# Constant products in TensorE's idle stretches, moved maxima and expert splits, and another end of the tile loop

## Chip, cores and metric

The kernel runs on one core of one Trainium2 chip. The metric is the device time of one execution in microseconds; the lower the better. A core has five engines with queues of their own: TensorE (products, transposes), VectorE, ScalarE, GpSimd (POOL in the rows), and SyncE (SP), which here only issues transfers.

## What is computed

Four batches of 512 rows of 512 numbers pass through two layers with residuals. The first is an "expert" in SmoothQuant int8 arithmetic, once per batch; the second is a mixture of 8 experts with the best 2 per row.

```python
def _smooth_quant_linear(x, w):
    amax_x = max|x| over rows;  amax_w = max|w| over outputs
    s = maximum(sqrt(maximum(amax_x, EPS) / maximum(amax_w, EPS)), EPS)
    xs = x / s;  ws = w * s
    x_scale = maximum(max|xs| per row, EPS) / 127;  w_scale likewise per output
    x_q = clip(round(xs / x_scale), -127, 127);  w_q = clip(round(ws / w_scale), -127, 127)
    return x_q @ w_q.T * x_scale * w_scale.T

def _expert_forward(xe, guw, dw):
    gate, up = split(_smooth_quant_linear(xe, guw), 2)
    return _smooth_quant_linear(silu(gate) * up, dw)

x = x + tanh(g_xattn) * _expert_forward(layernorm(x), fside, ctx)      # per batch
scores = layernorm(x) @ Wg.T;  the best 2 of 8 experts, softmax over the two
y = sum over the two: w * ((silu(xn @ W1[e].T) * (xn @ W2[e].T)) @ W3[e].T)
x = x + tanh(g_ffn) * y
```

## The kernel before

**First part: rounds.** `B` is 4 batches, `T` 4 tiles of 128 rows. Every engine has its own program, an order written out by hand, with the same loop `for r in range(B + 2)`, rounds 0 to 5. In round `r` the engines do the start of the first quantized layer of batch `r` (normalize, transpose, column maxima, smoothing factors), the rest of that layer and the start of the second for batch `r - 1`, and the rest of the second layer, the residual, the second normalization and the router scores for batch `r - 2`. A function called with a batch outside 0 to 3 does nothing. The order of the calls in the loops is the order of the queues.

Names that matter: on VectorE `first_weight_max` (L530, `aw`) and `second_weight_max` (L617, `ac`) take the largest absolute weight of each column; `first_stats` (L518) and `first_norm` (L542) normalize a batch; `first_row_scale` (L574) and `first_weight_scale` (L587) get the quantization scales from maxima; `first_gate` (L602) and `first_out` (L610) make `a`, the silu times up of the first layer; `second_col_max` (L627) its column maxima; `second_out` (L680) evacuates the second layer. On GpSimd L407 scales the weights, L429 adds the residual, and L393, L399 and L413 take roots as powers. On ScalarE L912 and L974 scale transposed data, L926 and L942 quantize, `first_silu` is L965, `second_scale` L974. On TensorE fp32 transposes (L1161, L1192, L1244, L1290) turn what the others read, L1219 and L1277 are the quantized products, and L1298 the router's products of 8 columns.

**Expert splits.** The experts' fp32 weights are split into two fp16 parts: `split_high_piece` on ScalarE (L899) writes `w_hi`, `split_low_piece` on VectorE (L505) writes the rest to `w_lo`, each in two pieces per expert. `load_w` on SP's queue brings the fp32 weights into a staging area. Experts 0, 1, 2 and 5 share one staging area, the others use places that are free for a while (`own_stage`). `SPLITS` is the order of the splits, and the semaphores `whi_s` and `wlo_s` count them. Before, expert 0 is split high at the end of round 0 and low in round 1, expert 1 high in round 4 and low in round 5.

**Second part: tiles.** After the last round VectorE sorts the rows to experts (routing), and 39 tiles of 128 gathered rows are computed: `up` (24 products of 352 columns, L1367), `turn_h` (3 transposes, L1375), `down` (9 products of 512 columns, L1384). GpSimd gathers the rows of later tiles and adds finished ones to the output, ScalarE and VectorE split the activations into two fp16 parts between the products. TensorE's program has the first tiles written out (`PEELED` = 3 turns of `XG` = 3 tiles), then a hardware loop over turns, then the remaining tiles. `expert(t)` reads the tile's expert number into a register. TensorE's turns are

```python
            for j in range(1, XG + 1):
                t = i * XG + j
                up(t, expert(t), j % XG, i + j // XG)
                down(t - 1, expert(t - 1))
                turn_h(t)
```

## Time and profile before

| | us |
|---|---|
| median of 3 runs | 484.75 (482.78 to 486.15) |
| profiled execution, its own time | 483.79 |
| its span, first to last instruction | 482.0 |
| TensorE busy | 365.1 |
| VectorE busy | 257.2 |
| ScalarE busy | 227.1 |
| GpSimd busy | 185.0 |

The mean granted clock of TensorE is 0.88 of full speed. The busy shares are averages over two unlike parts: up to 197 us the rounds, then the routing, and from 234 us the tiles. So the profile is read by stretches, and in each stretch the question is whose wait ends last. In the rows below PE is TensorE, PEld its weight loads, DVE VectorE, ACT ScalarE, POOL GpSimd.

### The profile page before, as it was taken

Reading aid. Unit: us, or ns where it says so; the run is one execution under the profiler, and the core shown is the slowest. Engines: PE = TensorE matmul, PEld = TensorE weight load, DVE = VectorE, ACT = ScalarE, POOL = GpSimd, SP = SyncE. Lnnn points to the kernel's source line nnn. Section 1 sums busy time; section 2 is a strip of 40 time slices with the busy share of each in tenths; the row PEclk is TensorE's granted clock in tenths of the full one; section 3 lists DMA queues with packets and bytes.
Section 4 is the critical chain, followed back from the end, with each engine's and each line's share of the span. In section 5 each row is a group of like instructions: output and inputs, shape, how many; then the busy total and the mean of one; then the engine's idle time right before and its main releaser. Section 6 shows DMA issues by size and latency. Waiting matters only on the chain.

```text
span 482.0 us, 7683 instructions
## 1 busy us (share of the span) xinstructions
PE 365.1 (76%) x2197; PEld 245.4 (51%) x2206; DVE 257.2 (53%) x483; ACT 227.1 (47%) x378; POOL 185.0 (38%) x200
## 2 busy tenths in 40 slices
PE   0634586958859655413998699999999999999992
PEld 0532474944845534401564365555655655655660
DVE  4569888898875585498766332222222322322210
ACT  1285397497498777415356233333333333333221
POOL 2320345255265232017055444444444444444222
PEclk9759779799798875555999899999999999999998
DMA  7764546864512955947766668777778777778733
GB/s 263 308 269 152 208 176 211 344 241 148 203 44 88 347 220 193 376 161 143 83 87 128 109 110 136 130 128 131 130 126 135 125 130 133 126 129 132 116 45 44
DMA packets 60646, 78.42 MB, mean 163 GB/s; under 512 B 43665, under 2 KB 43665, under 8 KB 56657
## 3 DMA queue, kind: packets, MB, share of 16 engines
q1 hardware_dynamic: 47904, 48.13, 35.1%
q0 software_dynamic: 8736, 20.45, 25.2%
q10 hardware_dynamic: 3984, 9.57, 5.2%
q8 instruction: 12, 0.20, 0.2%
q14 instruction: 10, 0.07, 0.0%
HBM read 49.04 MB, written 18.87 MB: 141 GB/s over the span
## 4 chain that ended last, share of the span: by engine, by line
PE 51%; DVE 17%; ACT 8%; issue 7%; DMA 7%; POOL 7%; SPq 0%; POOLq 0%; ACTq 0%; DVEq 0%
PE pH L1367 27%; PE pY L1384 14%; POOL w_hi L429 3%; DVE w_lo L505 3%; DMA w_stage<-wexp 2%; PE pB L1375 2%; ACT w_lo L1043 2%; DMA xn<-xn_rows,turn_ix 2%; PE pY L1298 2%; PE pB L1161 2%; DVE x_st L518 1%; POOL w_lo L421 1%; DMA x_in<-x_t 1%; ACT xn L926 1%; DVE ws_max L587 1%
## 5 line engine op out<-in xcount | busy, mean ns | idle before, releaser
L1367 PE MATMUL pH<-w_hi,a 128*128 x416 | 100.9, 322 | 17.6 <-DMA a<-first_space 10.7
L1384 PE MATMUL pY<-w_hi,first_space 128*128 x234 | 76.0, 379 | 2.8 <-DVE first_space L858 2.8
L853 DVE SCALAR_TENSOR_TENSOR first_space<-pH,first_space 128x352 f32<-128x352 f32 x39 | 20.4, 524 | 99.9 <-ACT first_space L1111 99.9
L1111 ACT ACTIVATE first_space<-pH 128x352 f32<-128x352 f32 x39 | 18.1, 464 | 111.7 <-PE pH L1367 108.0
L1367 PE MATMUL pH<-w_lo,a 128*128 x208 | 66.9, 322 | 0.0
L464 POOL DMA_INDIRECT rows<-x_in,turn_ix x33 | 56.7, 1718 | 18.3 <-issue 18.3
L1367 PEld LDWEIGHTS pH<-w_hi,a 128*128 128x128 f16 x416 | 41.7, 100 | 42.5 <-issue 21.1
L858 DVE TENSOR_TENSOR first_space<-pB,first_space 128x384 f16<-128x384 f32 x39 | 21.8, 558 | 52.8 <-ACT first_space L1115 52.8
L1367 PE MATMUL pH<-w_hi,xn 128*128 x208 | 48.7, 313 | 0.3 <-issue 0.3
L1121 ACT ACTIVATE x_in<-pY,y_tmp 128x512 f32<-128x512 f32 x39 | 26.8, 687 | 40.4 <-PE pY L1384 40.2
L1384 PE MATMUL pY<-w_lo,first_space 128*128 x117 | 44.3, 379 | 0.0
L468 POOL COPY turn_ix<-y_tmp 128x2 uint32 (+1 forms) x34 | 8.2, 241 | 93.1 <-DMA rows<-x_in,turn_ix 46.1
L460 POOL DMA_INDIRECT xn<-xn_rows,turn_ix x33 | 33.7, 1020 | 10.1 <-issue 10.1
L1384 PEld LDWEIGHTS pY<-w_hi,first_space 128*128 128x128 f16 x234 | 22.9, 98 | 28.2 <-issue 3.4
L1161 PE MATMUL pA<-ident,xn 128*128 128x128 f32 x64 | 13.9, 379 | 26.9 <-ACT xn L926 15.2
L1367 PE MATMUL pH<-w_lo,xn 128*128 x104 | 32.5, 313 | 0.0
L429 POOL TENSOR_TENSOR w_hi<-w_hi,y_tmp 128x512 f32<-128x512 f32 x16 | 19.9, 1276 | 27.8 <-DVE y_tmp L680 27.8
L1367 PEld LDWEIGHTS pH<-w_lo,a 128*128 128x128 f16 x208 | 20.8, 100 | 10.4
L1367 PEld LDWEIGHTS pH<-w_hi,xn 128*128 128x128 f16 x208 | 20.3, 98 | 11.0 <-issue 0.6
L1161 PEld LDWEIGHTS pA<-ident,xn 128*128 128x128 f32 x64 | 11.4, 199 | 28.4 <-ACT xn L926 16.4
L1106 ACT ACTIVATE first_space<-xn 128x512 f16<-128x512 f32 x26 | 16.2, 623 | 18.9 <-DMA xn<-xn_rows,y_tmp 14.5
L505 DVE SCALAR_TENSOR_TENSOR w_lo<-w_stage,w_hi 128x2176 f16<-128x2176 f32 x10 | 23.9, 2415 | 1.4 <-POOL r_shift L438 1.4
(205 smaller groups left out, 729.2 us busy)
## 6 DMA issues: line engine op xcount, KB each, us to landing
w_stage<-wexp SPq DMA_DIRECT2D x10, 1088.0 KB, 8.2
w_hi<-w_turned SPq DMA_DIRECT2D x4, 1024.0 KB, 6.0
w_hi<-w_t SPq DMA_DIRECT2D x4, 1024.0 KB, 5.7
w_hi<-x_t SPq DMA_DIRECT2D x4, 1024.0 KB, 8.4
rows<-w_hi ACTq DMA_DIRECT2D x4, 1024.0 KB, 5.7
x_in<-x_t SPq DMA_DIRECT2D x3, 1024.0 KB, 7.6
xn_rows<-w_lo ACTq DMA_DIRECT2D x3, 1024.0 KB, 12.7
w_lo<-wexp SPq DMA_DIRECT2D x2, 1088.0 KB, 8.2
```

Of the source, the lines that this page charges most:

```text
L429: g.tensor_tensor(x_res[:, t, :], x_res[:, t, :], y_tmp[:, t % 2, :], ALU.add).then_inc(s["res_s"], 1)
L460: g.indirect_dma_start(out=xg[:, j, :], out_offset=None, in_=xn2_rows, in_offset=bass.IndirectOffsetOnAxis(ap=ids, axis=0)).then_inc(gathe ...
L464: g.indirect_dma_start(out=rows, out_offset=bass.IndirectOffsetOnAxis(ap=ids, axis=0), in_=y_out[:, j, :], in_offset=None, compute_op=ALU. ...
L505: v.scalar_tensor_tensor(out=piece(w_lo, e, n), in0=stage_of(e)[n], scalar=WSCALE, in1=piece(w_hi, e, n), op0=ALU.mult, op1=ALU.subtract). ...
L853: v.scalar_tensor_tensor(out=h[:, 0:H], in0=pH[1][:, 0:H], scalar=1.0 / WSCALE, in1=gate_s[:, :], op0=ALU.mult, op1=ALU.mult).then_inc(s[" ...
L858: v.tensor_tensor(h_lo[:, :, :].rearrange("p k m -> p (k m)"), pB[0][:, 0:HP], h_hi[:, :, :].rearrange("p k m -> p (k m)"), ALU.subtract). ...
L1106: act.activation(x_parts[j][:, 0:D], xg[:, j, :], ACT.Copy).then_inc(s["x_hi_s"], 1)
L1111: act.activation(gate_s[:, :], pH[0][:, 0:H], ACT.Silu, scale=1.0 / WSCALE).then_inc(s["gate_s_s"], 1)
L1121: act.activation(y_out[:, j, :], pY[0][:, :], ACT.Copy, scale=slot_w[:, bass.ds(t, 1)]).then_inc(s["y_ready"], 1)
L1161: last = pe.transpose(out[:, t * P:(t + 1) * P], src[:, t, k * P:(k + 1) * P], ident[:, :])
L1367: last = pe.matmul(pH[part][:, 0:H], xT[j][:, half + k, :], weights(ws, e, lo, lo + H), start=(k == 0 and m == 0), stop=(k == KD - 1 and m ...
L1384: last = pe.matmul(pY[0][:, :], hs[:, k, :], weights(ws, e, lo, lo + D), start=(k == 0 and m == 0), stop=(k == KH - 1 and m == 2))
```

## The change

TensorE gets `keep_clock(bank, n)`: `n` products of two constant tiles, `ones` times `before` (bf16, 128 x 512 columns), into a bank of PSUM that is free at that point; nobody reads the result. They stand at 12 places: before the first transposes of round 0 (30), around the broadcasts and scaled rows of each round (14, 7 and 8 in round 1, 4 and 5 in rounds 2 to 4), before the transposes of `a` in round 1 (16), around `second_broadcast` in rounds 1 and 4 (3 and 5), between the router's transposes in rounds 2 to 4 (3), twice in round 5 (10 and 32) and before tile 0 (32). In rounds 1 to 4 a wait for `s2bc_s` stands ahead of them.

VectorE: `second_weight_max(0)` moves from round 0 to round 1, `first_weight_max(1)` within round 1 to a place ahead of `first_stats`; the low split of expert 0 moves from round 1 to two places in round 4; that of expert 1 is divided, with one piece at the start of round 5. ScalarE: the high splits of experts 0 and 1 move from the ends of rounds 0 and 4 into rounds 1 and 2. Expert 1 gets its own staging area in `w_lo`, and SP issues `load_w(2)` before `load_w(3)`. TensorE's turn begins with `down` and ends with the next tile's `up`; the sequence of its instructions is the same.

```diff
-        wl_own = {3: [s["wl0_3"], s["wl1_3"]], ...
+        wl_own = {1: [s["wl0_1"], s["wl1_1"]], 3: [s["wl0_3"], s["wl1_3"]], ...
-        own_stage = {3: [w_lo[:, 4, :].bitcast(F32), w_hi[:, 5, :].bitcast(F32)],
+        own_stage = {1: [w_lo[:, 3, :].bitcast(F32), w_lo[:, 4, :].bitcast(F32)],
+                     3: [w_lo[:, 4, :].bitcast(F32), w_hi[:, 5, :].bitcast(F32)],
-        STAGED_THERE = {4: 3, 5: 3, 7: 4, 6: 7}
+        STAGED_THERE = {3: 1, 4: 3, 5: 3, 7: 4, 6: 7}
             if e == 3:
                 eng.wait_ge(s["a_s"], T * B)
+                eng.wait_ge(s["wlo_s"], split_no(1, 1))
+            load_w(sp, 2)
             load_w(sp, 3)
-            load_w(sp, 2)
...
             for r in range(B + 2):                                   # VectorE
+                if r == B + 1:
+                    split_low_piece(1, 0)
                 second_a_scale(r - 2)
                 second_c_scale(r - 2)
                 first_row_scale(r - 1)
                 first_weight_scale(r - 1)
+                if r == 1:
+                    second_weight_max(0)
+                    first_weight_max(1)
+                if r == B:
+                    split_low_piece(0, 0)
+                if r == B + 1:
+                    split_low_piece(1, 1)
                 first_stats(r)
                 if r < 2:
                     first_norm(r, range(T))
-                if r == 1:
-                    split_low(0)
-                if r == B + 1:
-                    split_low(1)
...
-                first_weight_max(r)
+                if r != 1:
+                    first_weight_max(r)
...
                 first_gate(r - 1, 1)
+                if r == B:
+                    split_low_piece(0, 1)
                 first_out(r - 1, 0)
...
                 if r == 0:
                     first_smooth(0)
-                second_weight_max(r)
+                else:
+                    second_weight_max(r)
...
                 second_rows(r - 2, 3)                                # ScalarE
-                if r == B:
+                if r == 1:
+                    split_high(0)
+                if r == 2:
                     split_high(1)
                 second_scale(r - 1)
                 second_broadcast(r - 1)
                 first_scale_x(r, range(KD))
                 first_broadcast(r)
-                if r == 0:
-                    split_high(0)
...
+            def keep_clock(bank, n):                                 # TensorE
+                for _ in range(n):
+                    pe.matmul(bank[:, :], ones[:, :], before[:, :].rearrange("p (a m) -> p a m", a=1).to_broadcast([P, T, P]),
+                              start=True, stop=True)
...
+                if r == 0:
+                    keep_clock(pB[0], 30)
                 if r == 2:
                     pe.wait_ge(s["wg_in_s"], 16)
+                if 0 < r <= B:
+                    wait(pe, "s2bc_s", r - 1)
+                    keep_clock(pY[1], 14 if r == 1 else 4)
                 first_broadcast(r - 1)
+                if 0 < r <= B:
+                    keep_clock(pY[1], 7 if r == 1 else 5)
                 first_scaled_rows(r - 1)
+                if r == 1:
+                    keep_clock(pY[1], 8)
+                if r == B + 1:
+                    keep_clock(pA[0], 10)
...
                 first_product(r - 1, 2)
+                if r == B + 1:
+                    keep_clock(pA[0], 32)
...
                 first_product(r - 1, 3)
+                if 2 <= r <= B:
+                    wait(pe, "y_s", T * (r - 2) + 2)
+                    keep_clock(pY[1], 3)
...
                 router_product(r - 2, 0)
+                if r == 1:
+                    keep_clock(pB[0], 16)
...
+                if r in (1, B):
+                    keep_clock(pY[0] if r == 1 else pA[0], 3)
                 second_broadcast(r - 1)
+                if r in (1, B):
+                    keep_clock(pY[0] if r == 1 else pA[0], 5)
                 second_scaled_rows(r - 1)
...
+            keep_clock(pB[0], 32)
             pe.wait_ge(s["te_s"], 1)
...
+            up(1, expert(1), 1, 0)
             def turn(i):
                 for j in range(1, XG + 1):
                     t = i * XG + j
-                    up(t, expert(t), j % XG, i + j // XG)
                     down(t - 1, expert(t - 1))
                     turn_h(t)
+                    up(t + 1, expert(t + 1), (j + 1) % XG, i + (j + 1) // XG)
...
-            turns = (NT - 1) // XG
+            turns = (NT - 2) // XG
```

## Rows read from the trace of the kernel before

**Rows 1.** Chain that ended last, in the tile loop: start, us, what.

```profile
283.64 3.58 PE pH L1367 x24
...
289.49 3.58 PE pH L1367 x24
...
331.85 3.75 PE pH L1367 x24
...
350.00 3.75 PE pH L1367 x24
```

**Rows 2.** Instructions in time: start, us, engine, line, operation, out<-in, xcount [idle before <-releaser].

```profile
231.04 1.34 PE L1398 MATMUL pY<-second_space,x_in 128*128 128x78 f16 x32
...
343.69 0.10 PEld L1367 LDWEIGHTS pH<-w_hi,a 128*128 128x128 f16 x1 [0.16 <-issue]
...
350.00 0.10 PEld L1367 LDWEIGHTS pH<-w_hi,a 128*128 128x128 f16 x1 [0.52 <-issue]
```

**Rows 3.** Instructions in time, rounds 0 and 1.

```profile
21.33 4.94 POOL L407 TENSOR_TENSOR w_hi<-w_hi,first_space 128x512 f32<-128x512 f32 x4 [3.52 <-ACT first_space L919]
...
24.99 2.02 ACT L899 ACTIVATE w_hi<-w_stage 128x2176 f16<-128x2176 f32 x1 [3.74 <-DMA w_stage<-wexp]
...
29.42 2.44 DVE L518 BATCH_NORM_STATS2 x_st<-x_in 128x6 f32<-128x512 f32 x4
...
32.21 1.52 ACT L942 ACTIVATE w_hi<-w_hi,round_col,w_rq 128x512 f32<-128x512 f32 x2
...
32.56 1.01 POOL L393 TENSOR_TENSOR x_rstd<-x_var,minus_half 128x4 f32<-128x4 f32 x1 [6.29 <-DVE x_var L524]
...
36.00 1.92 DVE L542 TENSOR_SCALAR xn<-x_in,x_mv,x_rstd 128x512 f32<-128x512 f32 x4 [3.51 <-PE pH L1161]
...
37.83 4.75 DVE L505 SCALAR_TENSOR_TENSOR w_lo<-w_stage,w_hi 128x2176 f16<-128x2176 f32 x2
...
39.31 0.81 PE L1219 MATMUL pA<-wqT,first_space 128*128 128x512 bf16 x3 [1.26 <-ACT wqT L951]
...
45.11 0.41 DVE L602 TENSOR_TENSOR first_space<-pA,first_space 128x256 f32<-128x256 f32 x1
...
53.66 1.27 ACT L974 ACTIVATE w_hi<-pB,is 128x512 f32<-128x512 f32 x2 [5.49 <-DVE is L649]
```

**Rows 4.** Instructions in time: transposes and products at either clock.

```profile
32.39 1.97 PE L1161 MATMUL pA<-ident,xn 128*128 128x128 f32 x8 [7.89 <-ACT xn L926]
...
35.72 1.09 PE L1161 MATMUL pA<-ident,w_hi 128*128 128x128 f32 x8
...
109.30 1.70 PE L1277 MATMUL pB<-second_space 128*128 128x512 bf16 x4
```

**Rows 5.** Instructions in time, rounds 2 and 4.

```profile
61.43 0.69 DVE L574 TENSOR_REDUCE xs_max<-pA 128x1 f32<-128x512 f32 x1 [0.60 <-PE pA L1192]
...
91.60 1.27 ACT L974 ACTIVATE w_hi<-pB,is 128x512 f32<-128x512 f32 x2 [4.49 <-DVE is L649]
...
144.70 0.75 DVE L680 SCALAR_TENSOR_TENSOR y_tmp<-pY,a_sc,first_space 128x512 f32<-128x512 f32 x1 [1.91 <-PE pY L1277]
...
156.85 0.48 DVE L610 SCALAR_TENSOR_TENSOR a<-pA,x_sc,w_hi 128x256 f32<-128x256 f32 x1 [2.85 <-ACT w_hi L965]
```

**Rows 6.** Instructions in time: router's narrow products of round 3, and round 5.

```profile
91.07 2.82 PE L1298 MATMUL pY<-wgT,w_lo 128*128 128x8 f32 x24
...
166.49 0.69 DVE L656 TENSOR_REDUCE as_max<-pB 128x2 f32<-128x512 f32 x1 [2.59 <-PE pB L1244]
...
185.75 1.97 PE L1290 MATMUL pB<-ident,w_lo 128*128 128x128 f32 x8 [8.46 <-ACT w_lo L1043]
...
190.16 6.84 PE L1298 MATMUL pY<-wgT,w_lo 128*128 128x8 f32 x32
```

**Rows 7.** Chain that ended last, at the start of the tiles.

```profile
227.89 4.67 DVE w_lo L505 x2
```

**Rows 8.** TensorE by stretch: from:to, us, busy (instructions), clock, DMA share, GB/s.

```profile
87.00:88.00 1.00, 1.00 (x6) 0.50 1.05 412
```

More of the change, by code:

```diff
@@ L214, in build_program @@
             r_stats r_aggr r_var_s r_rstd_s r_turn_s r_shift_s xn2_s xn2_turn xn2T_s router score_s x_out_s xn2_out_s gate_t_s
-            wl0 wl1 wl0_3 wl1_3 wl0_4 wl1_4 wl0_6 wl1_6 wl0_7 wl1_7 whi_s wlo_s
+            wl0 wl1 wl0_1 wl1_1 wl0_3 wl1_3 wl0_4 wl1_4 wl0_6 wl1_6 wl0_7 wl1_7 whi_s wlo_s
             rt exp_s used_s prefix table idx_s te_s table_free
@@ L219, in build_program @@
         wl = [s["wl0"], s["wl1"]]
-        wl_own = {3: [s["wl0_3"], s["wl1_3"]], 4: [s["wl0_4"], s["wl1_4"]], 6: [s["wl0_6"], s["wl1_6"]], 7: [s["wl0_7"], s["wl1_7"]]}
+        wl_own = {1: [s["wl0_1"], s["wl1_1"]], 3: [s["wl0_3"], s["wl1_3"]], 4: [s["wl0_4"], s["wl1_4"]], 6: [s["wl0_6"], s["wl1_6"]], 7: [s["wl0_7"], s["wl1_7"]]}
         xT_s = [s["xT0"], s["xT1"], s["xT2"]]
@@ L896, in split_high_piece @@
                     act.wait_ge(wl[n], 16 * (SHARED.index(e) + 1))
-                if e in STAGED_THERE and e != 4:
+                if e in STAGED_THERE and e not in (3, 4):
                     act.wait_ge(s["wlo_s"], split_no(STAGED_THERE[e], 1 if e == 5 else 0))
@@ L1415, in _ @@
             for t in range(turns * XG + 1, NT):
-                up(t, expert(t), t % XG, t // XG)
                 down(t - 1, expert(t - 1))
                 turn_h(t)
+                if t + 1 < NT:
+                    up(t + 1, expert(t + 1), (t + 1) % XG, (t + 1) // XG)
             down(NT - 1, expert(NT - 1))
```

## Prediction

> **What bounds the kernel now.** I read the profile in this order: the stretches of 10 us, to see who is busy where; the chain of waits that ended last; then the instructions in order of time for rounds 0 to 5 and for the start of the tile loop; last, TensorE's granted clock in stretches of 1 us. Two halves come out. Up to about 197 us six rounds overlap the two quantized layers of neighbouring batches, and from 234 us one tile of experts follows the next.
>
> In the tile loop TensorE sets the time. A tile without a loop end takes 289.49 - 283.64 = 5.85 us, three tiles with one loop end take 350.00 - 331.85 = 18.15 us, so a trip costs 18.15 - 3 x 5.85 = 0.60 us more than its work [rows 1]. In the weight loads the place is seen: after `turn_h` the next load ordinarily comes after 0.16 us of idle time, at the loop's end after 0.52 us [rows 2].
>
> In the rounds VectorE and ScalarE set the time, with TensorE between them. In round 1 VectorE is the last: its first `first_gate` starts at 45.11 us, directly behind the split of expert 0 (4.75 us, to 42.58) and the weight maximum `aw` with its two small operations (45.11 - 42.58 = 2.53 us), while the products it needs began at 39.31 us [rows 3]. TensorE's clock matters where VectorE or ScalarE wait for transposes: eight fp32 transposes take 1.97 us at half clock (1.2 GHz) and 1.09 us at full clock (2.4 GHz) [rows 4].
>
> **Rounds 0 and 1.** Three things leave VectorE's and ScalarE's way: `second_weight_max(0)` goes behind the scales, `split_high(0)` leaves the end of round 0 (two of 2.02 us [rows 3]), and `split_low(0)` leaves round 1. What then is late? POOL's scaling of the weights ends at 21.33 + 4.94 = 26.27 us as before [rows 3]. The last maximum over 128x1024 behind it is half of `aw`'s 128x2048, about 1.2 us, and two small operations bring the weight scale to 27.9. VectorE now does `second_weight_max(0)` (half of 2.53, say 1.4) and `first_weight_max(1)` (2.5), to 31.9; statistics and small operations took 36.00 - 3.51 - 29.42 = 3.07 us, to 35.0; POOL's power 1.01 with its hand-overs, to 36.1; four norms 1.92, to 38.1 with the hand-over [rows 3]. That is when `first_gate` can start. The products are no obstacle: ScalarE needed 39.31 - 32.21 = 7.1 us from its first quantized weights to them; it can now begin at 27.9, so they begin near 35.0 [rows 3]. Gain 45.1 - 38.1 = 7.0 us. At full clock the transposes ahead of `second_col_max` give 0.7 of their 0.88 us more. Together 7.7.
>
> `split_high(0)` now stands between `first_silu(0, 3)` and `second_scale(0)`, where ScalarE is idle for 5.49 us; it needs 4.04 [rows 3]. It costs nothing; without that gap it would cost 4. `split_high(1)` stands at the same place of round 2, 4.49 us idle [rows 5]: nothing, but with only 0.45 to spare. Expert 1 gets its own staging, so SP waits for nothing new until `load_w(3)`, which now waits for the second half of expert 1's low split, in round 5. Queued behind it on SP are only the store of `xn2` and loads 5 and 4, which wait for the end of round 5 anyway, and expert 3's own split comes behind that end too. Nothing; if that cover were gone, the 8 us of a load.
>
> **The constant products.** There are 30 + 53 + 36 + 8 + 42 + 32 = 201, of 512 columns. One costs 0.43 us at half clock (1.70 for four [rows 4]) and 0.22 at full clock (three in 0.81, of which the last shows its latency [rows 3]). The 30 of round 0 start once the constants are set, near 2.7 us: they end at 15.5 if all run at half clock, at 9.2 at full clock, near 12 with half of the stretch cold. VectorE takes the column maxima only behind its 128x2048 maximum, near 14: nothing. The 14 and 7 of round 1 (3.0 and 1.5 us) lie under VectorE's maxima, POOL's power and ScalarE's scaling; the 16 (3.5 us) lie between the last product (35.0 + 3.5) and the last of `a` (38.1 + 3.6): 42.0 against 41.7. Nothing, at full clock.
>
> **Rounds 2 to 4.** VectorE waits 0.60 us for cold transposes ahead of the row maxima of round 2 [rows 5], and a maximum takes it 0.69 us where cold transposes for it take half of 1.97; warm, the last of the four maxima comes 1.2 us earlier, of which POOL's scaling leaves about 0.9 to what follows, and 0.6 come at the round's end: 1.5 together. Rounds 3 and 4 are nearly full on VectorE: 0.3 each. In the other direction `split_low_piece(0, 0)` (half of 4.75) starts in round 4 where VectorE was free, 144.70 - 1.91 = 142.79, and ends at 145.2, where `second_out` could start at 144.70 and POOL's residual hangs on it [rows 5]: 0.5 lost. The second piece goes into the 2.85 us that VectorE waits for the first silu [rows 5]. Sum 1.5 + 0.3 + 0.3 - 0.5 = 1.6. Bounds: 4 if every cold stretch goes, -2 if the nine products of each round run at half clock ahead of the transposes.
>
> **Round 5.** `split_low_piece(1, 0)` (2.4) falls into 2.59 us of waiting [rows 6]. The ten products (2.2 us) lie under the maxima and quantizations of `a`. In the chain from the scaled rows to `cscbc` the transposes are half as long; ScalarE's own work hides most of it: 1.1. The 32 products (7.0 us) lie in the 8.46 us in which TensorE waited for the normalized rows [rows 6], and the router finds full clock: its 32 narrow products took 6.84 us cold, 24 took 2.82 warm, which is 3.8 for 32 [rows 6]: 3.1 less, plus 0.7 in the last transposes. Together 4.9. Nothing hides this: the routing waits for the scores.
>
> **Start of the experts.** With 32 products before it `up(0)` runs at full clock and saves some 2.4 us. But VectorE is in the split of expert 4 from 227.89 to 232.56, and only behind it comes tile 0 [rows 7]. Value 0; if the order were looser, up to 1.5.
>
> **TensorE's loop.** The order of the instructions stays `up(t+1)`, `down(t)`, `turn_h(t+1)`; only the loop's end moves from behind `turn_h` to behind `up`. There the sequencer has time: it hands over a pair of load and product every 0.042 us (32 in 1.34 [rows 2]), so 24 pairs in 1.0 of the 3.58 us that they run [rows 1]. The loop's end lies under that, and `down` behind it waits for `h_lo`, which is there earlier. If that cover is gone, the end costs what it does now. Eight loop ends, each between 0.36 (0.52 - 0.16) and 0.60 (the period): I take 0.41, near the directly seen one, since the reads of the expert's number stay: 3.3 us. Bounds 2.9 and 4.8; 0 if it isn't hidden.
>
> **The sum**: 7.7 + 1.6 + 4.9 + 0 + 3.3 = 17.5 us. The profiled execution took 483.8, so 466.3; the median of the runs is 1.0 above it, so about 467.
>
> **Rivals.**
> 1. The clock doesn't hold. At 87 to 88 us TensorE is busy all the time, with transposes, and the clock is at half [rows 8]. If that happens in spite of the added products, the 1.6 become 0, the router keeps 1.1 of its 4.9, and products ahead of transposes cost up to 2: 473 to 478. For it: that row. Against: the row at 35.72 is full clock after transposes alone [rows 4], and in round 3 the narrow products ran warm [rows 6]. Chance 0.13. The Trainium skill ("TensorE: Matmul & The Clock Gate", Part 4) says that full clock doesn't engage for transpose mode; by that the transposes would all stay slow, about 4 us of the sum would go, and it would be near 471. The row at 35.72, eight transposes in 1.09 us, disagrees.
> 2. The loop's end isn't hidden behind `up` but shows ahead of `down`: 3.3 less, 470.6. For it: the end's length is seen only where little work was queued. Against: the rate of hand-over. Chance 0.07.
> 3. The moves don't shorten round 1, because something I took as ready (the transposed `c`, the second batch's `x` and weights, ScalarE's gap) comes late: up to 7 less, 474. Against: `first_gate` follows directly upon the two blocks. Chance 0.06.
> 4. Slower, by one mechanism: the constant products never raise the clock and stand in the way at 0.43 us each. The 30 and 14 with 16 cold transposes between them end at 25.2 and bring POOL's scaling from 21.33 to 26.5, 5 late; the 16 of round 1 cost 3.7, rounds 2 to 4 another 4, the 32 of round 5 take 13.8 in a gap of 8.46, 5.3; with about 2 in smaller ones 20 us lost, against 7.0 + 3.3 that need no clock: 493.5, near 494 on the median's scale. It decides from 10 us of lost time on, so from about half of that. Against: at 32.39 TensorE began cold after 7.89 us of idle time, and at 35.72 it was warm [rows 4]. Chance 0.04.
>
> **How the numbers follow.** The forecast, 461 to 472, has 0.70. The range to 475 takes in rivals 2 and 3 and half of the first; the lower end is 467 less 1.5 (loop), 2.4 (rounds), 1.5 (experts) and some rounding. About 0.8 lies inside. One per cent is 4.8 us, about what a measurement of this kernel can tell from no change: faster by more than that, below 479.9, 0.91, which is the forecast with most of rivals 1 to 3; within it 0.05 (two of them together); slower 0.04.
>
> **What would show it.** The first `first_gate` near 38 us (right: 37 to 39.5; wrong: over 42). `split_high` on ScalarE ending ahead of `is2` in rounds 1 and 2. The granted clock at full from round 1 on and through the router's last 32 products, which take under 4.2 us. `second_out` of round 4 behind a piece of the split, by about 0.5. `up(0)` at full clock, with tile 0 on VectorE still directly behind a split. In the loop, three tiles in 17.6 to 17.8 us, no 0.52 us ahead of `up` and none ahead of `down`. The prediction is wrong in its main part if the first `first_gate` doesn't come at least 5 us earlier, or the router's products stay above 6 us.

## The result and the profile after

| | before | after |
|---|---|---|
| median, us | 484.94 (482.78 to 486.15, 4 runs) | 471.26 (467.44 to 473.40, 4 runs) |
| profiled execution, its own time | 483.79 | 473.40 |
| its span | 482.0 | 471.7 |
| TensorE busy | 365.1 | 399.8 |

The ratio after to before is 0.9714, 95% interval 0.9642 to 0.9786: 13.7 us less by the medians, in the range of 461 to 475 and 4.3 us above the forecast of 467. The profiled execution is the slowest of the four of after; its 10.4 us (483.79 - 473.40) are what the trace can account for. The same kernel on another chip had a median of 472.43.

The page of the kernel after, its busy times and its slices of 1/40 of the span (11.8 us each):

```profile
PE 399.8 (85%) x2398; PEld 251.0 (53%) x2407; DVE 257.6 (55%) x483; ACT 225.7 (48%) x378; POOL 185.8 (39%) x200
...
PEclk9989989999889895569799799999999999999998
```

TensorE is 34.7 us busier. The added products take 53.9 us (three groups on line 1317, of 22.2, 19.2 and 12.5), so its other work got 19 us shorter. The granted clock is near full through most of the rounds, with one deep dip, to 5, 5 and 6, in the 16th to 18th slice, some 177 to 212 us.

The kernel after in order of time, rounds 0 and 1 (start, us, engine, line, operation, xcount, idle time before and what ended it):

```profile
2.70 8.88 PE L1317 MATMUL pB<-before,ones 128*128 128x512 bf16 x30 [2.70 <-POOL trash_id L386]
...
21.57 1.29 DVE L576 TENSOR_REDUCE xs_max<-pA 128x1 f32<-128x512 f32 x2 [3.28 <-PE pA L1203]
...
27.82 0.18 DVE L595 RECIPROCAL w_rq<-w_sc 128x4 f32<-128x4 f32 x1
...
32.02 2.44 DVE L520 BATCH_NORM_STATS2 x_st<-x_in 128x6 f32<-128x512 f32 x4
...
35.13 0.81 PE L1230 MATMUL pA<-wqT,first_space 128*128 128x512 bf16 x3 [1.26 <-ACT wqT L962]
...
36.21 1.91 DVE L544 TENSOR_SCALAR xn<-x_in,x_mv,x_rstd 128x512 f32<-128x512 f32 x4 [1.12 <-POOL x_rstd L395]
...
38.04 0.42 DVE L604 TENSOR_TENSOR first_space<-pA,first_space 128x256 f32<-128x256 f32 x1
...
41.01 3.91 ACT L910 ACTIVATE w_hi<-w_stage 128x2176 f16<-128x2176 f32 x2
...
45.84 1.26 ACT L985 ACTIVATE w_hi<-pB,is 128x512 f32<-128x512 f32 x2 [0.92 <-DVE is L651]
```

These answer to [rows 3]. The weight scale is ready at 27.8 (forecast 27.9), statistics start at 32.0 (31.9), the products at 35.1 (35.0), the norms at 36.2 (36.1), and `first_gate` at 38.04 instead of 45.11 (38.1). `split_high(0)`, ScalarE's two at 41.01, ends at 44.92, and ScalarE then waits 0.92 us for what releases `second_scale(0)`: no cost.

The same view, from the end of round 5 to the first tiles:

```profile
175.13 1.36 PE L1301 MATMUL pB<-ident,w_lo 128*128 128x128 f32 x8 [1.47 <-ACT w_lo L1054]
177.82 1.86 PE L1301 MATMUL pB<-ident,w_lo 128*128 128x128 f32 x8 [1.33 <-ACT w_lo L1062]
179.47 6.83 PE L1309 MATMUL pY<-wgT,w_lo 128*128 128x8 f32 x32
...
218.08 1.34 PE L1439 MATMUL pY<-second_space,x_in 128*128 128x78 f16 x32
219.95 2.42 DVE L507 SCALAR_TENSOR_TENSOR w_lo<-w_lo,w_hi 128x2176 f16<-128x2176 f32 x1
222.28 0.52 DVE L864 SCALAR_TENSOR_TENSOR first_space<-pH,first_space 128x352 f32<-128x352 f32 x1
222.86 0.90 PE L1415 MATMUL pB<-ident,first_space 128*128 128x128 f32 x3 [3.43 <-DVE first_space L864]
...
230.69 0.52 DVE L864 SCALAR_TENSOR_TENSOR first_space<-pH,first_space 128x352 f32<-128x352 f32 x1 [2.82 <-ACT first_space L1122]
```

The router's 32 products took 6.83 us, as before [rows 6]: TensorE had waited 1.47 us between the added products and the first transposes, and 1.33 us between the two groups of transposes. At 222.28 tile 0 follows directly on the split of expert 4, as in [rows 7]; TensorE had waited 3.43 us for it, and tile 1 came 230.69 - 222.28 = 8.41 us later. TensorE by stretch (from:to, us, busy, clock, DMA share, GB/s) shows the clock there:

```profile
177.00:178.00 1.00, 0.18 (x2) 0.96 0.00 0
178.00:179.00 1.00, 1.00 (x6) 0.50 0.87 328
...
219.40:222.80 3.40, 0.02 (x1) 0.93 0.19 64
222.80:224.00 1.20, 1.14 (x5) 0.50 0.00 0
224.00:228.00 4.00, 4.00 (x15) 0.50 0.34 66
```

Both drops, to 1.2 GHz, follow on a time in which TensorE waited. That isn't the only kind. At the end of round 4 the same view, from a finer division, has the clock fall at 154.0 in full work:

```profile
153.50:154.00 0.50, 0.50 (x5) 1.00 0.93 373
154.00:154.50 0.50, 0.50 (x4) 0.52 1.11 463
154.50:155.00 0.50, 0.50 (x3) 0.50 1.06 442
```

TensorE had been at transposes and the narrow products of `router_product` since 149.59, with three of `keep_clock` behind them, and the five products of `keep_clock` that begin at 154.01 ran at half clock, in 2.31 us. There they stood in the way: the transposes of `second_scaled_rows` (L1255) could begin only behind them, and VectorE waited for these transposes.

```profile
152.74 0.17 DVE L647 TENSOR_SCALAR s_col<-s_raw 128x2 f32<-128x2 f32 x1 [0.81 <-POOL s_raw L415]
...
154.01 2.31 PE L1317 MATMUL pA<-before,ones 128*128 128x512 bf16 x5
...
156.11 1.69 PE L1255 MATMUL pB<-ident,w_hi 128*128 128x128 f32 x8
157.21 1.32 DVE L658 TENSOR_REDUCE as_max<-pB 128x2 f32<-128x512 f32 x2 [1.36 <-PE pB L1255]
```

From `s_col` to these transposes it is 156.11 - 152.74 = 3.37 us; in the kernel before it was 165.34 - 163.13 = 2.21.

The chain that ended last, in the tile loop of the kernel after:

```profile
353.08 3.65 PE pH L1407 x24
...
370.85 3.70 PE pH L1407 x24
```

Three tiles take 17.77 us instead of 18.15 [rows 1]: 0.38 less for each loop end. In the weight loads the largest gap in this stretch is now 0.21 us, and the 0.52 of [rows 2] is gone.

A table of how far the kernel after is ahead of the one before, by what both traces show, says where the 10.3 us of span come from. The end of the statistics is taken where GpSimd starts the power behind them (`r_rstd`):

| point | before | after | ahead |
|---|---|---|---|
| first `first_gate` | 45.11 | 38.04 | 7.1 |
| statistics' end, rounds 2, 3, 4 | 78.91, 116.08, 152.16 | 69.86, 105.80, 141.78 | 9.1, 10.3, 10.4 |
| the same, round 5 | 183.55 | 172.93 | 10.6 |
| router scores copied | 197.04 | 186.35 | 10.7 |
| tile 0's first step on VectorE | 232.47 | 222.28 | 10.2 |
| `up` of tile 7 | 277.79 | 269.87 | 7.9 |
| last `up` | 464.63 | 453.78 | 10.9 |
| end of the span | 482.0 | 471.7 | 10.3 |

### The profile page after: what moved, and what is told of

It reads as the page before. It is cut to its first block, busy times and chain, and to the rows that moved or that the text cites. A ratio compares the mean times of both kernels' runs of the same rounds, so it can differ in the third digit from the quotient of the medians.

```text
span 471.7 us, 8104 instructions
## 1 busy us (share of the span) xinstructions
PE 399.8 (85%) x2398; PEld 251.0 (53%) x2407; DVE 257.6 (55%) x483; ACT 225.7 (48%) x378; POOL 185.8 (39%) x200
## 3 DMA queue, kind: packets, MB, share of 16 engines
q1 hardware_dynamic: 47904, 48.13, 36.2%
## 4 chain that ended last, share of the span: by engine, by line
PE 52%; DVE 17%; ACT 11%; issue 7%; DMA 7%; POOL 6%; POOLq 0%; ACTq 0%; SPq 0%; DVEq 0%
PE pH L1407 28%; PE pY L1424 14%; POOL w_hi L431 3%; DMA rows<-x_in,turn_ix 3%; PE pY L1309 2%; PE pB L1415 2%; ACT w_lo L1054 2%; DVE ax L552 2%; DVE w_lo L507 2%; ACT w_hi L923 2%; DVE xs_max L576 1%; DVE x_st L520 1%; DMA x_in<-x_t 1%; ACT xn L937 1%; DMA rows<-x_in,y_tmp 1%
## 5 line engine op out<-in xcount | busy, mean ns | idle before, releaser
L466 POOL DMA_INDIRECT rows<-x_in,turn_ix x33 | 54.6, 1654 | 17.8 <-issue 17.8
L470 POOL COPY turn_ix<-y_tmp 128x2 uint32 (+1 forms) x34 | 9.7, 284 | 93.6 <-ACT x_in L1132 46.8
L1407 PEld LDWEIGHTS pH<-w_lo,a 128*128 128x128 f16 x208 | 20.9, 101 | 10.6
L1317 PE MATMUL pB<-before,ones 128*128 128x512 bf16 x78 | 22.2, 454 | 2.7 <-POOL trash_id L386 2.7
L409 POOL TENSOR_TENSOR w_hi<-w_hi,first_space 128x512 f32<-128x512 f32 x16 | 19.8, 1269 | 8.9 <-ACT first_space L930 8.9
L1415 PE MATMUL pB<-ident,first_space 128*128 128x128 f32 x117 | 19.6, 277 | 3.7 <-DVE first_space L864 3.7
## 6 DMA issues: line engine op xcount, KB each, us to landing
xn_rows<-w_lo ACTq DMA_DIRECT2D x3, 1024.0 KB, 13.7
```

The lines of the kernel that those rows point to most:

```text
L409: g.tensor_tensor(w_in[:, t, :], w_in[:, t, :], s_bc[:, :], ALU.mult).then_inc(s["ws_s"], 1)
L466: g.indirect_dma_start(out=rows, out_offset=bass.IndirectOffsetOnAxis(ap=ids, axis=0), in_=y_out[:, j, :], in_offset=None, compute_op=ALU. ...
L1317: pe.matmul(bank[:, :], ones[:, :], before[:, :].rearrange("p (a m) -> p a m", a=1).to_broadcast([P, T, P]), start=True, stop=True)
L1407: last = pe.matmul(pH[part][:, 0:H], xT[j][:, half + k, :], weights(ws, e, lo, lo + H), start=(k == 0 and m == 0), stop=(k == KD - 1 and m ...
L1415: last = pe.transpose(pB[0][:, k * P:(k + 1) * P], h[:, k * P:(k + 1) * P], ident[:, :])
```

## The experiments

Each ratio is to the kernel before on the same chip, and kernels run on different chips are better compared by these ratios than by their medians. The questions: which part of the change carries the time; what the missing 3.2 us of the router are; where the 2.3 us between tile 0 and the loop went.

**The products alone left out.**

```diff
 def keep_clock(bank, n):
-    for _ in range(n):
+    for _ in range(0):
```

> The changed kernel with every constant product taken out; the moved maxima and splits and the moved loop end stay. The theory (part of what the products give in the rounds is given back: in the profiled execution the router ran at half clock anyway, and up(1) fell to half clock and lost about 2.6 us): the moves give 7.1 us, the loop's end 3.0, the second piece of a split in round 4 takes 0.5, so about 9.5 us under the kernel before, ratio near 0.980; the products together are then worth 3 to 4 us of the median. Rival (the products are worth what was forecast, and something else failed): ratio near 0.979 as well, but with up(1) at half clock here too. Rival (the products as a whole give nothing or cost time): ratio at or under 0.971.

Median 476.67 (474.94 to 480.51, 6 runs), ratio 0.9871 (0.9828 to 0.9914): moves and loop together give some 6 us, less than the 9.5 expected here. The products give the rest: 5.4 us by the medians (476.67 - 471.26), 7.6 by the ratios (0.9871 against 0.9714). Its trace is ahead of before by 5.9 us at the first gate (39.21), 7.2 in round 3, and only 4.3 in round 5 (179.22) and at the scores (192.71). In round 1 cold transposes cost 1.2 us that the forecast had not priced: the row maxima wait for them, and the weight scale is ready at 28.99 instead of 27.82.

The 2.9 us between round 3 and round 5 are not simply the price of the low splits. In round 4 some 1.1 us go, with `second_out` at 138.22 directly behind a piece of the split. But 2.0 us go behind it, at a small operation of GpSimd:

```profile
146.81 2.42 DVE L507 SCALAR_TENSOR_TENSOR w_lo<-w_stage,w_hi 128x2176 f16<-128x2176 f32 x1
147.09 2.19 POOL L440 TENSOR_TENSOR r_shift<-r_turn,r_rstd 128x4 f32<-128x4 f32 x1
```

It began 0.28 us behind the start of VectorE's split and ended with it, and ScalarE's second normalization waited. Otherwise it takes 0.20 us: in the kernel after it ran at 142.88, ahead of the split at 143.11. Ten traces here have this split there; in eight `r_shift` began first and took 0.20, in two (this one and the wider round 1 below) the split began first and it took 2.19. So up to 2 us of what separates the traces with and without products come from this order, which moves by tenths of a us, and not from TensorE's clock itself.

**The loop's end alone, in the kernel before.**

```diff
+            up(1, expert(1), 1, 0)
...
-                    up(t, expert(t), j % XG, i + j // XG)
                     down(t - 1, expert(t - 1))
                     turn_h(t)
+                    up(t + 1, expert(t + 1), (j + 1) % XG, i + (j + 1) // XG)
```

> The kernel before with the loop's end moved behind up, and nothing else. Theory: three tiles with a loop end go from 18.15 to 17.77 us, eight times 0.38, so 3.0 us less, ratio 0.994. Rival (the 3 us in the changed kernel come from other states of the buffers and not from the place of the loop's end): three tiles stay at 18.1 and the ratio at 1.000.

Median 482.73 (480.51 to 484.18, 12 runs), ratio 0.9965 (0.9936 to 0.9993), 0.3 to 3.1 us. In its trace the last `up` comes at 461.81 instead of 464.63, 2.8 us earlier, with everything up to tile 0 within 0.3 us of before. Tile 7 is 0.4 us ahead already, so 2.4 us are the loop's: its three tiles take 17.82 instead of 18.15 us, but one early tile in it started 0.7 us late. The loop term stands.

**The products alone, in the kernel before**: the 12 places of `keep_clock` with their waits, none of the moves, the old loop end.

```diff
+                if r == 0:
+                    keep_clock(pB[0], 30)
...
+                if 0 < r <= B:
+                    wait(pe, "s2bc_s", r - 1)
+                    keep_clock(pY[1], 14 if r == 1 else 4)
                 first_broadcast(r - 1)
...
+            keep_clock(pB[0], 32)
             pe.wait_ge(s["te_s"], 1)
```

> The kernel before with all 201 constant products, and neither the moved maxima and splits nor the moved loop end. Theory (the gains add, as in the forecast): the products alone give 3 to 6 us, most of it in rounds 1, 2 and 5, ratio 0.990. Rival (the products need the moves, since in the old order the 14, 7 and 16 end where VectorE is busy with the split for 4.7 us and the clock falls again): 1 to 2 us, ratio 0.997.

Median 484.94 (479.37 to 490.44, 12 runs), ratio 0.9996 (0.9963 to 1.003). By the median the products are worth nothing on the old order, against 5 to 8 us on the new one. The trace is that of the fastest of the twelve runs (479.37) and is 4.4 us ahead of before at the end, through the router: its 32 products took 4.07 us, and the scores come 4.6 us earlier. So it can't show why the median stands still, but it shows where gains are lost in rounds 0 and 1, in order of time:

```profile
20.78 1.09 PE L1192 MATMUL pA<-ident,w_hi 128*128 128x128 f32 x8 [0.59 <-ACT w_hi L912]
...
22.26 1.22 DVE L617 TENSOR_REDUCE ac<-w_lo 128x2 f32<-128x1024 f32 x1 [4.08 <-DMA w_lo<-c_turned]
...
23.93 1.27 DVE L574 TENSOR_REDUCE xs_max<-pA 128x1 f32<-128x512 f32 x2
...
28.92 2.02 ACT L899 ACTIVATE w_hi<-w_stage 128x2176 f16<-128x2176 f32 x1 [2.00 <-DMA w_stage<-wexp]
...
33.67 1.97 PE L1161 MATMUL pA<-ident,xn 128*128 128x128 f32 x8 [9.19 <-ACT xn L926]
...
46.57 0.41 DVE L602 TENSOR_TENSOR first_space<-pA,first_space 128x256 f32<-128x256 f32 x1
```

First, the transposes at 20.78 are at full clock, yet VectorE reads them at 23.93 only: `second_weight_max(0)`, in the old order ahead of that, waits for the load of `c_turned` to 22.26. In the kernel after this maximum has been moved away and VectorE starts at 21.57. Second, `split_high(0)` at the end of round 0 waits 2.00 us for its second load, TensorE stands idle for 9.19 us, and the next transposes are at half clock in spite of eight products before them. The first gate comes 1.5 us later than before. The change takes `split_high(0)` out of this place too. These two places are seen in a trace; that they are what keeps the median at 484.94 was not tested.

**The low and high splits of expert 0 back at their old places**, the rest as in the change.

```diff
+                if r == 1:
+                    split_low(0)
...
-                if r == B:
-                    split_low_piece(0, 0)
...
-                if r == 1:
-                    split_high(0)
...
+                if r == 0:
+                    split_high(0)
```

> The change with one move undone: the low split of expert 0 is back in round 1 and its high split back at the end of round 0. Theory (the split stood on the path of round 1): the two pieces of the low split, 4.7 us, stand again behind the norms and ahead of the first gate, so the first first_gate starts at 42.5 to 43 us instead of 38.0, the scores' copy comes 3.5 to 5 us later, and rounds 4 and 5 get back up to 1 us; the time is 4 us above the change, 475 to 477. Rival (TensorE's products are late next, so that the split lay beside other work): first_gate at 38 to 40, time as the change within 1 us.

VectorE in round 1:

```profile
37.37 1.92 DVE L544 TENSOR_SCALAR xn<-x_in,x_mv,x_rstd 128x512 f32<-128x512 f32 x4 [2.36 <-PE pH L1170]
39.20 4.75 DVE L507 SCALAR_TENSOR_TENSOR w_lo<-w_stage,w_hi 128x2176 f16<-128x2176 f32 x2
43.87 0.42 DVE L604 TENSOR_TENSOR first_space<-pA,first_space 128x256 f32<-128x256 f32 x1
```

One run, 480.21 where 475 to 477 was expected, its span 478.5 against 471.7. The gate is at 43.87, 5.8 us later: the 4.75 of the split and 1.2 in which the norms wait for the transposes behind ScalarE's split. By this trace the moves of these two splits carry most of what round 1 gains.

**The change once more, unchanged.**

> The changed kernel as it is, once more, beside the others on the same chip. Theory: two groups of times, near 467.5 where the router's products run at full clock and 471 to 473 where they run at half clock; the profile shows which of the two it fell into, with 3.8 or 6.8 us for the 32. Rival: one group around 471 whatever the router shows.

Median 472.43 (469.50 to 477.30, 6 runs), ratio 0.9732 (0.9690 to 0.9773). Its trace is much like the first one: gate 37.92, router's products cold at 6.84, `up(1)` in 6.15 us; from the statistics of round 4 to those of round 5 it takes 32.9 us where the first took 31.2, since the clock had fallen already at the narrow products, and eight added ones (1.44 and 2.34 us) ran at half clock ahead of `second_broadcast`'s and `second_scaled_rows`' transposes. The times don't fall into two groups. The run of 469.50 has a mean granted clock of 0.944, that of 475.23 one of 0.931: the scatter of this kernel goes roughly with how well the clock holds.

**A bridge ahead of tile 0's transposes**: 14 products more behind the table products.

```diff
+            keep_clock(pB[0], 14)
```

> The changed kernel with 14 more constant products between the table's products and turn_h(0), which fill 3.0 of the 3.4 us in which TensorE stood idle there. Theory (that idle time let the clock fall just when up(1) began, because up(0) had ended earlier): up(1) takes 3.6 to 3.8 us instead of 6.35, tile 6 and all behind it come 2 to 2.6 us earlier where the split of expert 6 on VectorE doesn't hold them, and the time is 1.5 to 2.5 us less than the changed kernel's, near 469. Rival (the clock falls there for another reason, or tiles 3 to 6 wait for gathers and splits and not for TensorE): up(1) short, yet the time the same within 0.5 us.

Median 469.04 (467.85 to 473.44, 6 runs), ratio 0.9719 (0.9676 to 0.9762). In the trace `up(1)` takes 3.75 us as before, and of the idle time ahead of it 0.47 us are left. The ratio is that of the change (0.9714 and 0.9732) within the intervals, so a gain in time isn't shown.

**A bridge ahead of the router.**

```diff
-                    keep_clock(pA[0], 32)
+                    keep_clock(pA[0], 38)
...
+                if r == B + 1:
+                    keep_clock(pA[0], 6)
```

> The changed kernel with 38 instead of 32 products in round 5 and 6 more between the router's second and third transposes, where TensorE was idle for 1.47 and 1.33 us. Theory (these idle times let the clock fall at 177.9 us, and so 3.1 of the forecast 4.9 us were missed): the 32 narrow products take 3.8 instead of 6.83 us and the time is 3 to 3.8 us less than the changed kernel's, near 467.5. Rival (narrow products and transposes let the clock fall whatever stands between them): the 32 stay near 6.8 and the time stays at 471.

Median 469.40 (467.94 to 470.63, 6 runs), ratio 0.9706 (0.9673 to 0.9740), again that of the change within the intervals, and not the 467.5 us expected. In the trace the router's 32 products take 4.04 us. And `up(1)` takes 3.75 us here too, though nothing was added ahead of it:

```profile
221.34 0.55 PE L1417 MATMUL pB<-ident,first_space 128*128 128x128 f32 x3 [1.80 <-DVE first_space L864]
```

In this execution the clock fell inside `up(0)`, which took 5.43 us instead of 3.75 and so ended later; it left a wait of 1.80 us ahead of `turn_h(0)` instead of 3.43, and behind that the clock was full.

**Both bridges.**

> The changed kernel with both bridges: 38 and 6 products around the router's transposes, 14 ahead of turn_h(0). Theory (whether the router's 32 narrow products find full clock differs from one execution to the next in the changed kernel, because the idle times ahead of them sometimes let it fall; bridged, they find it always, and up(1) too): median near 467.5, spread smaller than the changed kernel's 467.4 to 473.4, ratio 0.966. Rival (the falls of the clock come at moments that no bridge here reaches): median 469 to 471, as with one bridge.

Median 467.47 (465.94 to 470.43, 6 runs), ratio 0.9666 (0.9630 to 0.9702): the lowest median, though its interval still meets that of the change. Three kernels further down have ratios as low. Its trace, TensorE in round 5 and at the first tiles:

```profile
176.66 1.36 PE L1301 MATMUL pB<-ident,w_lo 128*128 128x128 f32 x8 [0.17 <-ACT w_lo L1054]
177.86 1.46 PE L1317 MATMUL pA<-before,ones 128*128 128x512 bf16 x6
179.35 1.11 PE L1301 MATMUL pB<-ident,w_lo 128*128 128x128 f32 x8
180.30 3.64 PE L1309 MATMUL pY<-wgT,w_lo 128*128 128x8 f32 x32
...
220.26 0.55 PE L1417 MATMUL pB<-ident,first_space 128*128 128x128 f32 x3 [0.55 <-DVE first_space L864]
```

Hardly any idle time is left ahead of the router, and its 32 products take 3.64 us, the 3.8 of the forecast. Tile 1 is 225.49 - 219.69 = 5.80 us behind tile 0, as in the kernel before (238.26 - 232.47 = 5.79), and not 8.41.

But a bridge isn't what decides in each execution. In the trace of the first bridge alone, whose round 5 is that of the change, TensorE waits as long ahead of the router and stays at full clock:

```profile
176.41 1.36 PE L1301 MATMUL pB<-ident,w_lo 128*128 128x128 f32 x8 [1.46 <-ACT w_lo L1054]
179.09 1.11 PE L1301 MATMUL pB<-ident,w_lo 128*128 128x128 f32 x8 [1.32 <-ACT w_lo L1062]
180.04 3.64 PE L1309 MATMUL pY<-wgT,w_lo 128*128 128x8 f32 x32
```

Of the six traces with these waits three are cold (6.83 or 6.84: the change twice, and the one with expert 0's splits put back) and three warm (3.64 twice, and 4.07 with the products alone); the four with the bridge took 3.64 to 4.76. A filled gap has so far kept the router off the 6.8 us, but in three of these four the clock still fell inside the 32 products.

**No products in round 5** (neither the 10 nor the 32).

```diff
-                if r == B + 1:
-                    keep_clock(pA[0], 10)
...
-                if r == B + 1:
-                    keep_clock(pA[0], 32)
```

> The changed kernel without the 10 and the 32 constant products of round 5. Theory: TensorE is idle for about 8.5 us ahead of the router, the 32 narrow products take 6.8 us in every execution, the scores come 3.1 to 3.8 us later than where they find full clock, time 472 to 473. Rival (the 42 products don't set the router's clock): the time stays at the changed kernel's.

Median 473.80 (470.78 to 478.75, 4 runs), ratio 0.9737 (0.9684 to 0.9789), against 472.43 with them and 0.9732: the same by these runs. The router takes 6.83 us behind 8.04 us of idle time. Yet beside the change's second trace, which has a cold router too, this one is level at the statistics of round 4 (141.57 against 141.54) and 1.2 us later at those of round 5 (175.67 against 174.46) and at the scores (189.16 against 187.95): the transposes behind the ten products are cold without them, 1.97 us where they took 1.09. So the ten bring 1.2 us in a trace; the 32, where the router is cold in spite of them, nothing.

**No products ahead of `up(0)`.**

```diff
-            keep_clock(pB[0], 32)
             pe.wait_ge(s["te_s"], 1)
```

> The change without the 32 products ahead of up(0). Theory (a fast up(0) only makes the idle stretch ahead of up(1), 3.43 us, in which the clock falls): up(0) takes the place of that stretch at half clock, tile 0 comes as early on VectorE because the split of expert 4 still stands ahead of it. TensorE is idle for less than 2 us ahead of the transposes, but those are fp32 and it was at half clock before them, so up(1) stays near 6 us if the clock counts what came before, and 3.75 if only the idle stretch mattered. Time: the change's (471 to 473) in the first case, 2 to 2.5 less in the second. Rival (the 32 products bring something after all): 1 to 2.5 us more than the change.

Median 468.66 (466.17 to 469.68, 4 runs), ratio 0.9640 (0.9593 to 0.9687), lower than the change's 0.9714 and 0.9732 and than the 471 to 473 us expected in the first case. Tile 0 comes 219.53 - 183.96 = 35.6 us behind the scores, in the change 222.28 - 186.35 = 35.9: the 32 products don't bring it forward. `up(1)` still took 5.43 us, as the first case of the theory had it: TensorE waited 1.94 us ahead of the transposes, began `up(1)` at full clock and fell to half clock inside it. The profiled run had a warm router besides, so I don't put the whole difference down to these products; that they bring nothing is shown, that they cost something is likely.

**Both bridges, and 22 instead of 8 products in round 1.**

```diff
                 if r == 1:
-                    keep_clock(pY[1], 8)
+                    keep_clock(pY[1], 22)
```

> Both bridges of the best kernel so far, and 22 instead of 8 products behind the first scaled rows of round 1, where TensorE was idle for 3.64 us and then ran 8 transposes in 1.97 us at half clock. Theory: the 14 more (3.0 us at full clock) keep the clock, the transposes of batch 1 take 1.1 instead of 1.97 us, and at most 1 us comes out of it since VectorE's maxima and norms set the first gate (38.0 us): time 466.5 to 467.5, the same as with both bridges. Rival (half clock in 28 to 32 us delays ScalarE's weights and so the gate): first_gate at 37.0 or earlier, time 465.5 to 466.5. If the products stand in the way of the transposes: first_gate later than 38.5, time over 468.

The transposes of batch 1, 1.97 us at half clock in the change, behind an idle time of 3.64:

```profile
22.57 4.91 PE L1317 MATMUL pY<-before,ones 128*128 128x512 bf16 x22
...
28.09 1.09 PE L1172 MATMUL pA<-ident,xn 128*128 128x128 f32 x8 [0.62 <-ACT xn L937]
```

Median 468.95 (466.31 to 469.69, 6 runs), ratio 0.9647 (0.9611 to 0.9684). The clock holds, the gate stays at 37.93, and the time is that of both bridges within the intervals: VectorE sets this round. The profiled execution has lost 2.0 us in round 4 besides: its split began at 143.31, `r_shift` at 143.59, and that took 2.19 us.

**Both bridges, without the 32 products ahead of `up(0)`.**

> Both bridges, without the 32 products ahead of up(0). Theory (those 32 bring nothing because the split of expert 4 sets tile 0, and the bridge behind the table products can keep the clock alone): the first h of tile 0 stays 35.5 to 36 us behind the scores' copy, up(1) takes 3.75 us, and the time is that with both bridges, 466.5 to 468. Rival (the bridge alone starts too late, at half clock, and its 14 products push back turn_h(0)): up(1) at 5 to 6 us and the time 1.5 to 2.5 us higher, 469 to 470.

Median 468.83 (467.31 to 471.42, 6 runs), ratio 0.9663 (0.9631 to 0.9695), the ratio of both bridges. The trace has something of each side: `up(1)` is warm, in 3.74 us, but a cold `up(0)` of 5.76 us lets the bridge's 14 products end at 222.5, `turn_h(0)` starts 1.9 us behind tile 0's first step instead of 0.6, and tile 1 is 7.0 us behind tile 0 instead of 5.8. In these traces the 32 products buy at most this 1.2 us, and the medians don't show it.

## Why the prediction was right, and where not

**Rounds 0 and 1, 7.7 us: right in sum, not in its split.** Measured 7.1 at the gate and 7.8 at the following `s_inv`, 57.54 - 49.72. Each time of the chain came within 0.1 us. The split between its causes was off: the forecast gave all 7.0 us up to the gate to the moves, but without the products the gate is at 39.21, so the moves give 5.9 and the clock 1.2. Its 27.9 for the weight scale took the row maxima of round 0 as early, and with cold transposes they are not (28.99).

**Rounds 2 to 4, 1.6 us: 2.6 measured** (7.8 to 10.4), in the bounds, but made of larger parts. The trace with the products is 2.3 us ahead of the one without at round 2 and 4.2 at round 4. Without the products 2.9 us are lost from round 3 to round 5, where 0.5 was priced for the low split; 2.0 of them are GpSimd's stretched `r_shift`, which the forecast had not thought of and the change doesn't show. The 0.5 us themselves don't show there either: `second_out` of round 4 starts at 134.01, 10.7 us earlier than before. Rival 1's condition is half there: the clock is at 0.50 from 28 to 31, 62 to 65 and 154 to 157 us.

**Round 5, 4.9 us: failed.** The step was "the router finds full clock". From round 4 to the scores the lead grew by 0.3 us (10.4 to 10.7). I had counted the 8.46 us of waiting as filled by 7.0 us of products, and left out what stays: 1.47 us ahead of the first transposes and 1.33 between the first and the second group. With these the router was cold in three of six traces, and with them filled it took 3.64 to 4.76 us: the price, 3.8 for 32, was right, its condition was not met. The 0.7 us in the last transposes went the same way: from `r_rstd` to the scores it is 13.42 us instead of 13.49; with both bridges it is 9.51, 4.0 less where 3.8 was forecast. The 1.1 us in the chain to `cscbc` are another matter. The transposes there did get short (1.09 instead of 1.97 us, twice), and from the transposes of `second_scaled_rows` to the first `second_out` it is 9.46 us instead of 10.87. But 1.2 us had gone just ahead of them, where the five added products ran at half clock in the way (3.37 against 2.21 us, above). This is a cost that rival 1 names and the sum leaves out.

**Start of the experts, 0: failed.** Tile 0 indeed stays behind the split of expert 4 (35.43 us behind the scores before, 35.93 after). But the forecast let the faster `up(0)` end in nothing. It ends in idle time: the table products are over at 219.4, tile 0 comes at 222.28, and in these 3.4 us the clock falls, so that `up(1)` takes 6.4 us instead of 3.75 and the lead falls from 10.2 to 7.6 at tile 2. It doesn't stay there: 9.3 at tile 5, then 7.9 at tile 7, since `up` of tile 6 waits for its expert's split on VectorE in both kernels (3.95 us before, 4.28 after) and runs at half clock behind that for longer (6.44 us instead of 5.42). From tile 0 to tile 7 the lead shrinks by 10.2 - 7.9 = 2.3 us; with the first bridge, where `up(1)` is warm, by 0.5. I had given 0, and a gain of up to 1.5; a loss was outside what I allowed.

**The loop, 3.3 us: right.** 2.9 from tile 7's `up` to the last one, 0.38 per loop end against 0.41. The loop end alone gives 2.4 there and 2.8 at the last `up`. Rival 2 is out. The end of the span gives 0.6 back, 17.9 us behind the last `up` instead of 17.4; 0.3 of that is the last transfer, 4.92 instead of 4.64 us, and what costs the rest I haven't tested.

**The sum.** 7.7 + 1.6 + 4.9 + 0 + 3.3 = 17.5 against 7.8 + 2.6 + 0.3 - 2.8 + 2.9 - 0.6 = 10.2, which is the 10.3 of the spans but for rounding (the -2.8 is 0.5 up to tile 0 and 2.3 behind it). The medians show 3.3 us more than the profiled executions, because that of before lies 1.2 us under its median and that of after 2.1 above; so part of the nearness to 467 is luck. The kernel with both bridges, which meets the forecast's condition for the router, comes to 467.47, where the forecast stood, and there too the parts differ: in its trace 13.1 us at the scores instead of the forecast 14.2, then 1.3 from there to tile 7 instead of 0, and 3.4 in the loop.

**The rivals.** The first came true in part: 471.3 and 472.4 lie between the forecast and its 473. (The terms that it names, 1.6 + 3.8 + 2 = 7.4 us, reach 474.4 and not its 478.) Its reason, falls in the middle of transposes as in [rows 8], is there at 154 us; the two falls that cost most, at the router and at tile 0, come behind waits instead. The kernel after shows transposes at full clock again, eight in 1.04 us where half clock takes up to 1.97. By the rule named there (the Trainium skill, "TensorE: Matmul & The Clock Gate", Part 4) full clock doesn't engage for transpose mode; it doesn't hold here as stated. Whether transposes help to let the clock fall, as one could read the fall at 154 us, no run here separates. The third is out by the gate at 38.04. The fourth, slower, is out: the added products of round 1 ran at full clock, and even on the old order products alone brought 0, not a loss.

**Still open**: what makes the same waits fall in one execution and not in another, how much of the 5 to 8 us between the change and the kernel without its products is the clock and how much GpSimd's stretched operation, and which part needs which move. The late gate in the trace of the products alone is one reason seen; a kernel with single moves and all products wasn't tried.

## What to carry to other kernels

Products that are there for the clock are worth what the waits behind them allow: fill up to the instruction that is to be fast, between its groups too, and look at what idle time a faster piece opens next. Price them at half clock as well where the next work may have to wait for them: five took 2.31 us here and delayed transposes by 1.2. Look, too, at what small operations of another engine a moved piece of work can come to stand beside: in the kernel after 0.23 us separate the moved split from an order that costs 2 us. Move work off the path before pricing the products: here they gave nothing on the old order and 5 to 8 us on the new, by medians and ratios. For a loop's end look for a place behind work that is already queued: behind `up` it cost 0.33 to 0.38 us less a trip than behind `turn_h`.

## What I had not expected of the hardware

The clock doesn't always fall in the idle time itself. In the kernel without the start's products TensorE waited 1.94 us, then ran transposes and the first part of `up(1)` at full clock from 220.11, and was at half clock from about 221.8, while it was busy all the time. The same two waits of some 1.4 and 1.3 us left the clock at 2.4 GHz in three traces and at 1.2 GHz in three. At the start of the program 30 products behind 2.70 us of idle time took 8.88 us in all, where 0.22 each would be 6.6: their weight loads are 0.43 us apart up to 6.9 us and close together from 7.3 us on. And a GpSimd operation on 128x4 numbers, 0.20 us elsewhere, took 2.19 us in two traces, each time begun 0.28 us behind a split on VectorE and ended with it, and 0.20 in the eight where it began first.
